# Two early weight loads move from SyncE's queue to ScalarE's

### What is the reference?

```python
def layernorm(x): return (x - mean(x)) / sqrt(var(x) + 1e-5)

def cross(q, k, v):                      # 16 heads of 32
    qh, kh, vh = heads(q @ Wq + bq), heads(k @ Wk + bk), heads(v @ Wv + bv)
    logits = einsum('bhqd,bhkd->bhqk', qh, kh) / sqrt(32)
    return merge(einsum('bhqk,bhkd->bhqd', softmax(logits), vh)) @ Wo + bo

x = x + cross(layernorm(x), ctx, ctx)
x = x + linear_attention(layernorm(x))   # W_Q, W_K, W_V, softmax over heads' dims
x = x + channel_mix(layernorm(x))        # token shift, sigmoid gate, squared relu
```

### Which lines change?

The loads of the second block of query weights and of the first block of key weights are issued by ScalarE, behind the activation that loads its Sqrt table, and no longer by SyncE. The destinations, the sizes and the semaphores are the same.

```diff
@@ SyncE's block
             query_weights(0)
-            query_weights(1)
-            key_weights(0, 0)
             key_weights(0, 1)
             for i in range(4):
                 context_t(i)
@@ ScalarE's block
             act.wait_ge(S["eps_set"], 1)
             load_table(ACT.Sqrt)
+            act.dma_start(wq_sb[:, 1, :, :], wq[1]).then_inc(in_wq[1], 16)
+            act.dma_start(wkt_sb[:, 0, 0, :], wkt[0, 0]).then_inc(in_wkt[0], 16)
             deviation(0)
             load_table(ACT.Exp)
             absorbed_high(0, 0)
```

### What does the profiler show before the change?

How to read it: one execution, slowest core, us unless ns; L and a number is a source line. 1 busy time by engine, 2 the same in 40 slices (tenths; PEclk the granted TensorE clock), 3 DMA queues, 4 the chain that set the end, 5 groups by cost and what they waited for, 6 DMA issues and landing times.

```text
span 145.3 us, 3087 instructions; the slowest of 8 cores (143.7 to 145.3 us)
## 1 busy us (share of the span) xinstructions
PE 139.2 (96%) x1262; PEld 136.1 (94%) x1262; DVE 115.6 (80%) x213; ACT 85.6 (59%) x146; POOL 16.5 (11%) x36
## 2 busy tenths in 40 slices
PE   7997999999999999999999999999999979999991
PEld 7996999999999999999999999999999969986991
DVE  0438283989789999888399999999979949888874
ACT  4254544968498487851476595346395466985700
POOL 5300000000000000030000002079500010220000
PEclk9999999999999999999999999999999999999999
DMA  7679999999300000007999900071343400000001
GB/s 101 211 208 368 298 351 310 333 322 329 142 2 5 0 0 0 5 0 234 234 311 282 377 9 5 0 246 43 119 174 90 201 0 5 0 0 5 0 5 36
DMA packets 4621, 19.47 MB, mean 134 GB/s; under 512 B 512, under 2 KB 1024, under 8 KB 2816
## 3 DMA queue, kind: packets, MB, share of 16 engines
q1 hardware_dynamic: 4608, 19.28, 41.2%
HBM read 19.15 MB, written 0.13 MB: 133 GB/s over the span
## 4 chain that ended last, share of the span: by engine, by line
PE 83%; DVE 6%; DMA 6%; issue 1%; SPq 1%
PE ps L484 10%; PE ps L478 10%; PE ps L413 10%; PE ps L417 10%; PE ps L421 10%; PE ps L479 10%; DMA ct_raw<-in_ctx_t 6%; PE ps L341 5%; PE ps L353 3%; PE ps L551 3%; PE ps L515 2%; PE ps L365 1%; PE ps L389 1%; PE ps L567 1%; DVE ct_lo L971 1%
## 5 line engine op out<-in xcount | busy, mean ns | idle before, releaser
L478 PE MATMUL ps<-p_hi,cr_hi 128*128 128x264 f32 x120 | 30.7, 287 | 0.0
L479 PE MATMUL ps<-p_hi,cr_lo 128*128 128x264 f32 x120 | 30.4, 284 | 0.0
L479 PEld LDWEIGHTS ps<-p_hi,cr_lo 128*128 128x128 f32 x120 | 22.7, 189 | 0.0
L478 PEld LDWEIGHTS ps<-p_hi,cr_hi 128*128 128x128 f32 x120 | 22.6, 188 | 0.0
L413 PE MATMUL ps<-qp_hi,ct_hi 128*128 128x264 f32 x120 | 19.7, 286 | 0.0
L748 ACT ACTIVATE sc<-ps 128x264 f32<-128x264 f32 x32 | 12.4, 390 | 12.2 <-PE ps L421 10.3
L484 PE MATMUL ps<-p_lo,cr_hi 128*128 128x264 f32 x120 | 19.5, 285 | 0.0
L417 PE MATMUL ps<-qp_hi,ct_lo 128*128 128x264 f32 x120 | 19.5, 284 | 0.0
L421 PE MATMUL ps<-qp_lo,ct_hi 128*128 128x264 f32 x120 | 19.4, 283 | 0.0
L484 PEld LDWEIGHTS ps<-p_lo,cr_hi 128*128 128x128 f32 x120 | 16.6, 189 | 0.0
L417 PEld LDWEIGHTS ps<-qp_hi,ct_lo 128*128 128x128 f32 x120 | 16.5, 188 | 0.0
(11 more groups left out here) (222 smaller groups left out, 247.6 us busy)
## 6 DMA issues: line engine op xcount, KB each, us to landing
cr_raw<-in_ctx_r SPq DMA_DIRECT2D x4, 1024.0 KB, 22.6
ct_raw<-in_ctx_t SPq DMA_DIRECT2D x2, 1024.0 KB, 15.5
wq_sb<-in_wq SPq DMA_DIRECT2D x4, 256.0 KB, 6.9
wkt_sb<-in_wkt SPq DMA_DIRECT2D x4, 256.0 KB, 8.5
ct_raw<-in_ctx_t SPq DMA_DIRECT2D x4, 256.0 KB, 8.6
ct_raw<-in_ctx_t SPq DMA_DIRECT2D x2, 512.0 KB, 11.4
w_q_sb<-in_w_q SPq DMA_DIRECT2D x1, 1024.0 KB, 7.1
w_k_sb<-in_w_k SPq DMA_DIRECT2D x1, 1024.0 KB, 10.7
```

The source lines that it names most:

```text
L478: pe.matmul(o, cr_hi[:, t, d], hi, start=t == 0, stop=False)
L479: pe.matmul(o, cr_lo[:, t, d], hi, start=False, stop=False)
```

### What were the times without the change?

| what | before |
|---|---|
| time, median of 3 runs | 147.35 us (146.58 to 149.05) |
| the profiled execution's own time | 147.11 us |
| its span on the slowest core | 145.3 us (cores: 143.7 to 145.3) |
| PE busy | 139.2 us, 96% |
| DVE busy | 115.6 us, 80% |
| ACT busy | 85.6 us, 59% |
| DMA rate over the span | 134 GB/s |
| granted TensorE clock | 0.997 to 1.0 on every core |

### What was expected?

TensorE was taken to bound the kernel (span 96% matmul), so only what moves its start counts. 147.35 us - 0.4 (context sooner) + 0.1 (later weights) gave about 147.05 us, range 146.1 to 148.5 us.

### What happened to the run time?

Change in run time: +1.0%.

The changed kernel takes 148.34 us (median of 6 runs, 147.69 to 150.22), the kernel before 146.91 us (median of 6, 146.29 to 149.05). The ratio is 1.0102 with a 95% interval of 1.0066 to 1.0138: the change costs about 1%. The profiled execution took 147.69 us, with a span of 145.9 us on its slowest core.

The account below looks back on a forecast made before the run.

Parts of the forecast that it names:

- ScalarE's loads leave at about 2.3 and 2.7 us, when its activation has ended.: Kernel start: ScalarE's two loads were to leave then, after its warm-up activation, instead of at 1.65 and 2.12 us.
- What the two loads do to x: Kernel start, x's transfer: the prediction gave no term for any effect of ScalarE's loads on x.
- The key weights keep their 5.2 us of flight and just fit.: Before the first key product, wanted at 8.37 us: ScalarE's loads land at about 7.5 and 7.9 us, just in time.
- The prediction's rival: Shared transfers at the start: weights need 8.24 us, first key weights land 10.9 us, 2.5 us late; kernel about 148.5 us.
- The context is issued 0.94 us sooner, of which 0.4 us arrives.: SyncE's queue at the start: two issues fewer send context 0.94 us sooner; under half counted as sooner landing, 0.4 us.
- The ceiling of 1.4 us: TensorE's waits around the first logits: 0.92 us idle plus 0.19 and 0.30 us for later splits limit any gain.
- ScalarE pays nothing: ScalarE at the start: free from 2.24 us to 6.46 us, so issuing the two loads costs it nothing.
- 0.1 us back for later weights.: Kernel start: the weights moved to ScalarE come later, which adds 0.1 us to the forecast time.

### Why was the prediction wrong?

The prediction was 147.05 us, slightly faster, within 146.1 to 148.5 us. The time was 148.34 us, inside the range, but the change is slower by 1.0% (ratio 1.0066 to 1.0138), not faster.

The main cause: x, the first thing that TensorE needs, lands about 1 us late, and TensorE stands idle for it (0.1 to 0.6 us, where in the kernel before it did not). ScalarE's loads leave at 0.92 and 1.33 us, the first 0.17 us behind x's own issue, and x's flight grows from 1.9 to 2.6 us to 2.9 to 3.3 us. Holding ScalarE's loads to 1.40 us put x's flight at 2.0 to 2.4 us and took 1.0 us of the 1.9 us that the change cost on the chip of that run, by medians whose ranges overlap. Issuing x one place later on the old single queue, with no second queue at all, cost 0.8% by itself.

How the late x costs time is less settled. On single cores TensorE, after idling for x, ran its weight loads at 333 ns instead of 190 until 9.8 to 10.2 us (7.2 us at the latest before); on the slowest core of the profiled run the query products took 0.9 us more for it. With two warm-up products more, so that TensorE was busy until x landed, the changed kernel took 1.0035 of the kernel before (0.9981 to 1.0089) instead of 1.0107 (1.0046 to 1.0167), although its first product on x started 0.9 us later than in the kernel before. That points to the idle time and the slow pace behind it as most of the loss, and to the delay itself as little, but the two intervals overlap, so the shares are not shown. With two warm-up products fewer in the kernel before, idle time ahead of an early x cost nothing (1.0012, 0.9985 to 1.0040).

Step by step:

- *ScalarE's loads leave at about 2.3 and 2.7 us, when its activation has ended.* Wrong, and the step that failed first. They left at 0.92 and 1.33 us, while the table load (to 2.02 us) and the activation (to 2.24 us) still ran: the row of the activation shows when the engine was computing, and its queue issued without waiting for it.
- *What the two loads do to x.* The sum had no term for it, and this is the step that turned the forecast gain into a loss: x was taken to land as before. Its flight grew to 2.9 to 3.3 us. The Trainium skill, "DMA: Bandwidth & Descriptors", section "Queues, rings and completion order", says that each DMA engine takes turns between the queues that have work for it, packet by packet. The traces agree in part: in the changed kernel packets of both queues move side by side before x has landed, where with the loads held to 1.40 us the second queue's first packet moved after all of x's. But on four of the eight cores the first queue had moved only 0.01 to 0.02 MB by 2.3 us, against 0.06 to 0.08 MB in the kernel before, and the second queue's first packet came only at 2.7 to 3.0 us. Turns between packets do not explain that pause, and its cause stays open.
- *The key weights keep their 5.2 us of flight and just fit.* Right in its outcome (no key product waited for its weights in the changed kernel) and wrong in its reason. They flew 5.9 to 7.3 us and fitted only because they left 1.4 us sooner than assumed. With ScalarE's loads held until its activation had ended, which is when the prediction had them leave, they flew 7.5 to 9.1 us and the kernel took 158.08 against 154.32 us. The prediction's rival (the weights need the flight of the context, and the key weights land at 10.9 us) came about in that run, at 10.8 us on its slowest core, and cost 3.8 us, more than the rival's 1.2 us. So the change as the prediction read it would have been slower too, by this step.
- *The context is issued 0.94 us sooner, of which 0.4 us arrives.* The issue is right (2.11 against 3.06 us). The first tile's landing moved from 9.9 to 9.6 us in the median of the cores, a gain of 0.25 us, and not the 0.4 us of the sum, and this paid little: on six of eight cores TensorE went into the first logits without a wait already in the kernel before; one waited 0.3 us, and only the slowest 0.92 us. The ceiling of 1.4 us was read from one core and held for one core. In the changed kernel the tile landed at 10.9 to 11.5 us on three cores, and one of them still waited 0.86 us.
- *ScalarE pays nothing.* Right: its variance step still starts when VectorE lets it.
- *0.1 us back for later weights.* Not shown: no run isolates this term.

### What carries over to other kernels?

Before a load moves to another engine's queue, ask what is in flight when it will leave, and look for the small transfer at the head of the start path: here it was the one that counted. ScalarE's queue did not wait here for what ScalarE computed, so "behind" in the program was no delay; where one is wanted, put a semaphore there, and check both sides, since holding the loads for 0.5 us gave x its flight back and holding them for 1.4 us cost 3.8 us through late weights. At the start of a kernel read every core, as the slowest core's wait need not be another's, and see that TensorE's warm-up reaches the first input: two products more cost nothing here and may have saved 0.8 us.

### What did the runs show of the hardware?

- ScalarE issued a load at 0.92 us with a table load running from 0.74 to 2.02 us and an activation behind it to 2.24 us.
- A 256 KB load issued on a second queue 0.17 us behind a 78 KB load lengthened that one's flight from 1.9 to 2.6 us to 2.9 to 3.3 us (2.6 to 4.1 us on the chips of the experiments); issued 0.65 us behind, it left it at 2.0 to 2.4 us. The loads issued on the second queue at 2.27 and 2.68 us waited 6.0 to 7.0 us and 7.5 to 9.1 us, while the other queue's key weights, issued at 1.65 us, took 4.0 to 4.7 us.
- The weight loads' change from 333 to 190 ns came anywhere from about 4 to 10.2 us, by core and run. In the three traces of the changed kernel and in the one with x issued second, every core that was faster only after 8 us had idled until 4.0 us or later; cores that idled as long were sometimes faster from 7.1 us. The granted clock in the rows did not show it. Windows of core 3 of the changed kernel (PE busy, PEld busy, DVE, ACT, POOL, then PEclk, DMA share, GB/s):

```profile
4.00:8.00 4.00, 3.88 (x18) 3.88 (x19) 1.41 (x5) 0.54 (x2) 1.93 (x5) 1.00 0.99 173
8.00:12.00 4.00, 4.00 (x30) 4.00 (x30) 1.97 (x7) 1.27 (x2) 0.00 (x0) 1.00 0.83 308
```

- With ScalarE's loads held until x had landed, TensorE stood idle for late weights, the last time for 1.3 us up to 12.6 us, and its granted clock from 12 to 16 us was 0.50 (1.2 GHz), with weight loads of 338 ns. There the rows and the durations agree.
- The Trainium skill, "TensorE: Matmul & The Clock Gate", Part 1, names two clocks, 1.2 GHz for an idle or cold array and 2.4 GHz for a busy one. The durations here have that shape, while in the start phase the granted clock of the rows reads 1.00 (2.4 GHz) also where weight loads take 333 ns, so there the two differ and the duration of one weight load is the better witness. Why single cores change so late stays open.
